# Attention and feed-forward layer on eight cores: two of three "no low part" flags are made by VectorE alone

## The chip, the cores and the metric

The kernel runs on one Trainium2 chip, the same program on each of its 8 cores, each with one element of the batch. A core has TensorE (matrix products, PE in the profile; its weight loads are the row PEld), VectorE (DVE), ScalarE (ACT), GpSimd (POOL) and SyncE (SP, here the queue of all DMAs). The metric is the device time of the slowest core in microseconds, median over executions.

## What is computed

A transformer layer: a layer norm, then attention and a gated feed-forward part of the same input, both added to x.

```
xn = layernorm(x)                                   # x: (8, 512, 512), one (512, 512) per core
q, k, v = xn @ Wq.T, xn @ Wk.T, xn @ Wv.T           # 16 heads of 128
q, k = rope(q), rope(k)
y = softmax(causal(q @ k.T * scale)) @ v
attn = (y / 3) @ Wo.T
hdn = silu((xn @ gate_w.T) * gate_s) * ((xn @ up_w.T) * up_s)    # 1408 hidden columns
ffn = (hdn @ down_w.T) * down_s
out = x + attn + ffn
```

gate_w, up_w and down_w hold whole numbers from -1 to 1.

## The kernel before

**Products in parts.** TensorE multiplies rounded operands (type fp32r), so each operand is split: a high part (rounded copy, made by ScalarE) and a low part (the rest, made by GpSimd or VectorE). A product takes three passes, low x high, high x low, high x high (`products`, L229). For the feed-forward weights the low part can be zero everywhere; then the pass with the weights' low part may be left out, and a group of 12 matmuls becomes one of 8. The kernel does not assume this, it finds out while it runs.

**The flags.** For each of the 33 feed-forward weight tiles (11 hidden tiles j, each with gate, up and down) `low_part_size` writes one column of `lo_size` [128 x 33]: the largest absolute low part in each partition (VectorE, L995) or the sum of absolute low parts (ScalarE, L842). There are three flags: flag 0 stands for the first 3 columns (tile 0), flag 1 for the first 18 (tiles 0 to 5), flag 2 for all 33. Before the change every flag is made in the same way. `any_low_part` (VectorE): waits for the sizes, takes the largest of each partition (`lo_largest`, L1002), and turns it to 1.0 or 0.0 (`lo_any`, L1004). `count_low_parts` of TensorE (L645): a matmul of lo_any with a column of ones adds the 128 partitions up, into one number in a PSUM bank that is free at this time (`p_flag`). `count_low_parts` of VectorE (L1009): writes the integer `no_low`, 1 where that number is zero. TensorE's sequencer waits for it, loads it into a register (L714, L740, L745) and branches (L715, L741, L746) to a body with or without the low passes.

**The order around flags 1 and 2.** Each engine runs its instructions in the order in which they are written. TensorE, from the end of attention on: the four output projections of the last group of heads (`project_out(G - 1, t)`, banks p_v and p_o in turn, 12 matmuls each), the matmul of flag 1, `down(0)` (8 matmuls, banks p_sc and p_y), the branch on flag 1 (L740, L741), then `first_tiles`: gate_up(1), gate_up(2), down(1), gate_up(3), down(2), gate_up(4), down(3), gate_up(5), the matmul of flag 2, down(4). Then the branch on flag 2 (L745, L746) and `other_tiles`: gate_up(6), down(5), gate_up(7), down(6) and so on to the end. A gate_up(j) is two groups of 8, into p_q and p_k for an even j, into p_v and p_o for an odd one.

VectorE at flag 1: the last splits, `any_low_part(1)`, `count_low_parts(1)`, add_out (which adds the last output projection to acc; gate_up(1) waits for it before it takes the bank). At flag 2: the last two sizes, `any_low_part(2)`, gated(5) (the product of silu and up, L1113), `count_low_parts(2)`, and the split of hidden tile 5. ScalarE and VectorE make the silu, the product and its parts of each hidden tile (L817, L1113, L828, L1082); down(j) waits for them.

```
            def first_tiles(full):
                for j in range(J_EARLY, J_FIRST):
                    gate_up(j, full)
                    if J_EARLY < j < J_FIRST - 1:
                        down(j - 1, full)
                pe.wait_ge(silu_done, J_FIRST - 1)
                count_low_parts(2)
                down(J_FIRST - 2, full)
```

Of the kernel before, what the change touches and what calls it, by code (L numbers as in the profile page):

```python
# [11 lines left out]
ALU = mybir.AluOpType  # L12
# [2 lines left out]
F32R = mybir.dt.float32r  # L15
I32 = mybir.dt.int32
AX_X = mybir.AxisListType.X

CORES = 8
P = 128  # L20
# [7 lines left out]
J = INTER // P  # L28
# [51 lines left out]
J_EARLY, J_FIRST = 1, 6  # L80
FLAGS = 3
# [90 lines left out]
def units_at(point):  # L172
    return [u for u in range(len(UNITS)) if POINT[u] == point]
# [64 lines left out]
def build(nc, x_dram, w_dram, ffns_dram, down_dram, const_dram, out):  # L238
    x_tiles = x_dram.rearrange("(t p) d -> t p d", p=P)
    out_tiles = out.rearrange("(t p) d -> t p d", p=P)  # L240
    with ExitStack() as ctx:
        def sb(name, shape, dt=F32):
            return ctx.enter_context(nc.sbuf_tensor(name, shape, dt))

        def ps(name):
            return ctx.enter_context(nc.psum_tensor(name, [P, 512], F32))

        def sem(name):
            return ctx.enter_context(nc.semaphore(name))
# [26 lines left out]
        ones = sb("ones", [P, 1])  # L276
        lo_size = sb("lo_size", [P, 3 * J])
        lo_largest = sb("lo_largest", [P, FLAGS])
        lo_any = sb("lo_any", [P, FLAGS])
        no_low = sb("no_low", [1, FLAGS], I32)  # L280


# [15 lines left out]
        p_qk = [ps("p_q"), ps("p_k")]  # L298
# [13 lines left out]
        def gate_up_banks(j):  # L312
            return (p_v, p_o) if j % 2 else p_qk


        p_flag = [p_qk[0], gate_up_banks(0)[0], gate_up_banks(J_FIRST)[0]]

        x_in = [sem(f"x_in{t}") for t in range(TT)]
        tables_in = sem("tables_in")
# [6 lines left out]
        warm_set = sem("warm_set")  # L326
# [17 lines left out]
        lo_size_dve, lo_size_act = sem("lo_size_dve"), sem("lo_size_act")  # L344
        lo_all_done, lo_any_done = sem("lo_all_done"), sem("lo_any_done")
        lo_summed, lo_counted = sem("lo_summed"), sem("lo_counted")
        gate_done, up_done, silu_done = sem("gate_done"), sem("up_done"), sem("silu_done")
        hid_done, hid_hi, hid_lo = sem("hid_done"), sem("hid_hi"), sem("hid_lo")
        down_done, tile_done = sem("down_done"), sem("tile_done")
# [51 lines left out]
        def lo_units(point, engine):  # L401
            return [u for u in units_at(point) if LO_ON[u] == engine]
# [39 lines left out]
        def _(pe):  # L442
# [193 lines left out]
            def down(j, full):  # L636
                wait_hidden(j)
                for t in range(TT):
                    mm = down_tile(j, t, full)
                mm.then_inc(down_done, 1)  # L640

            def count_low_parts(flag):

                pe.wait_ge(lo_any_done, flag + 1)
                pe.matmul(p_flag[flag][0:1, 0:1], lo_any[:, flag:flag + 1], ones[:],  # L645
                          start=True, stop=True).then_inc(lo_summed, 1)

            def first_tiles(full):
                for j in range(J_EARLY, J_FIRST):
                    gate_up(j, full)  # L650
                    if J_EARLY < j < J_FIRST - 1:
                        down(j - 1, full)

                pe.wait_ge(silu_done, J_FIRST - 1)
                count_low_parts(2)
                down(J_FIRST - 2, full)

            def other_tiles(full):
# [42 lines left out]
            for s in range(H):  # L701
                g, t = divmod(s, HG)
                scores(s)
                if s < H - 1:
                    project(s + 1, 0)
                    project(s + 1, 1)
                else:


                    pe.wait_ge(const_set, 2)  # L710
                    count_low_parts(0)
                    project_out(g - 1, t, range(HG - 1))
                    pe.wait_ge(lo_counted, 1)
                    early_clear = pe.value_load(no_low[0:1, 0:1], min_val=0, max_val=1)  # L714
                    with pe.If(early_clear):  # L715
                        gate_up(0, False)
                    with pe.Else():
                        gate_up(0, True)
                transpose_probs(s)
                if g + 1 < G:  # L720
                    values(g + 1, t)
                elif s < H - 1:
                    project_out(g - 1, t)
                else:
                    project_out(g - 1, t, range(HG - 1, HG))
                attend(s)
                if 0 < g < G - 1:
                    project_out(g - 1, t)
            for t in range(TT):
                project_out(G - 1, t)  # L730

            pe.wait_ge(silu_done, 1)
            count_low_parts(1)
            with pe.If(early_clear):
                down(0, False)
            with pe.Else():
# [239 lines left out]
        def _(dve):  # L976
# [14 lines left out]
            def low_part_size(i):  # L991

                u = FFN0 + i
                dve.wait_ge(w_lo[LO_ON[u]], nth(u))
                nc.vector.reduce_max(lo_size[:, i:i + 1], w_part(u, LO).bitcast(F32), axis=AX_X,  # L995
                                     apply_absolute_value=True).then_inc(lo_size_dve, 1)

            def any_low_part(flag):
                n = FLAG_SIZES[flag]
                dve.wait_ge(lo_size_dve, SIZE_ON[:n].count("dve"))  # L1000
                dve.wait_ge(lo_size_act, SIZE_ON[:n].count("act"))
                nc.vector.reduce_max(lo_largest[:, flag:flag + 1], lo_size[:, 0:n], axis=AX_X).then_inc(lo_all_done, 1)  # L1002
                dve.wait_ge(lo_all_done, flag + 1)
                nc.vector.tensor_scalar(lo_any[:, flag:flag + 1], lo_largest[:, flag:flag + 1], 0.0, None,  # L1004
                                        ALU.is_gt).then_inc(lo_any_done, 1)

            def count_low_parts(flag):
                dve.wait_ge(lo_summed, flag + 1)
                nc.vector.tensor_scalar(no_low[:, flag:flag + 1], p_flag[flag][0:1, 0:1], 0.0, None,  # L1009
                                        ALU.is_equal).then_inc(lo_counted, 1)  # L1010

            def statistics(t):
# [119 lines left out]


            nc.vector.memset(y[:, 0, HI, 0, 0:2 * P].bitcast(F32), 0.0).then_inc(warm_set, 1)
            first = lo_units(START, "dve")
            statistics(0)
            variance(0)
# [31 lines left out]
            for s in range(H):  # L1169
                g, t = divmod(s, HG)  # L1170
                masked_max(s)
                if s == H - 1:
                    count_low_parts(0)
                invert(s, 0)
                if s:
                    split_y(s - 1)
                invert(s, 1)
                if s > HG:

                    add_out(*divmod(s - 1 - HG, TT))  # L1180
                if s:
                    split_units(3 * (s - 1) + C)
                else:
                    split_v(0, 3)
                    for u in first[4:]:
                        split_w(u)
                if s == H - 2:
                    low_part_size(first_sizes[1])
                if s < H - 1:
                    times_cos(0, s + 1)  # L1190
                    split_units(3 * s + A)
                    rope(0, s + 1)
                    times_cos(1, s + 1)
                    split_probs(s, [0])
                    rope(1, s + 1)
                    split_probs(s, [1, 2])
                    split_qk(0, s + 1)
                    split_qk(1, s + 1)
                    if s == H - 2:
                        low_part_size(first_sizes[2])  # L1200
                    split_units(3 * s + B)
                else:
                    for i in first_sizes[3:6]:
                        low_part_size(i)
                    split_units(3 * s + A)
                    dve.wait_ge(scales_in, 32)
                    gated(0)
                    split_probs(s, [0, 1, 2])
                    add_out(g - 1, t)
                    split_hidden(0)  # L1210
                if g + 1 < G:
                    split_v(g + 1, t)
                if s == H - 3:
                    low_part_size(first_sizes[0])
                if s == H - 2:
                    any_low_part(0)
            split_y(H - 1)

            units = lo_units(3 * (H - 1) + C, "dve")
            for t in range(TT - 1):  # L1220
# [2 lines left out]
                add_out(G - 1, t)  # L1223
                for u in share(units, t, TT - 1):
                    split_w(u)
            any_low_part(1)
            count_low_parts(1)
            add_out(G - 1, TT - 1)
            split_tail(J_EARLY - 1)
            for j in range(J_EARLY, J_FIRST - 1):  # L1230
# [2 lines left out]
                split_tail(j)  # L1233
                for i in share(sizes[len(first_sizes):], j - J_EARLY, J_FIRST - 1 - J_EARLY):
                    low_part_size(i)
            any_low_part(2)
            gated(J_FIRST - 1)
            count_low_parts(2)
            split_hidden(J_FIRST - 1)
            for j in range(J_FIRST, J):  # L1240
                gated(j)
# [55 lines left out]
```

## Time and profile before

| | |
|---|---|
| time, median of 3 runs | 330.52 us (330.3 to 360.02) |
| the profiled execution | 331.47 us, its span 329.8 us on the slowest core |
| spans of the eight cores | 327.2 to 329.8 us |
| TensorE busy | 322.1 us (98%) |
| VectorE, ScalarE, GpSimd busy | 222.4, 209.9, 170.7 us (67, 64, 52%) |
| DMA | 28.41 MB, mean 86 GB/s |

The span runs from the first to the last instruction of the slowest core, and every time in the rows counts from its start. In a row of the order of time stand the start, the duration, the engine, the line, the operation, out<-in, the shapes and how many instructions are put together; in brackets the idle time of the engine before it and who ended it. Matmuls are pipelined, so that a group's duration reaches into the next group: the distance of two starts is what a group takes.

### The profile page before, as it was taken

How to read it: one execution, taken by the hardware profiler on the slowest of the kernel's cores; microseconds unless marked ns; L12 is line 12 of the kernel's file. 1: busy time of each engine (PE TensorE's matmuls, PEld its weight loads, DVE VectorE, ACT ScalarE, POOL GpSimd, SP SyncE). 2: the span in 40 equal slices, each digit the busy share in tenths (PEclk: the TensorE clock that was granted, in tenths of full speed). 3: DMA queues.
4: the chain of work that ended last, by engine and by line, in shares of the span. 5: the costliest groups of instructions: out<-in, count | busy, mean ns of one | idle time of the engine just before them, and what ended most of it. 6: DMA issues, size and time to landing. Idle time of an engine off the chain costs nothing.

```text
span 329.8 us, 4884 instructions; the slowest of 8 cores (327.2 to 329.8 us)
## 1 busy us (share of the span) xinstructions
PE 322.1 (98%) x1635; PEld 275.1 (83%) x1635; DVE 222.4 (67%) x478; ACT 209.9 (64%) x457; POOL 170.7 (52%) x179
## 2 busy tenths in 40 slices
PE   8899999999999999999999999999999999999994
PEld 8788888888888888888888888888888878878883
DVE  5677858569966665859475656789999955551343
ACT  3458768679856564869464648698888766652320
POOL 3536565566855354487554545788977541310004
PEclk9999999999999999999999999999999999999998
DMA  7823321022640102135302020546546355100003
GB/s 198 236 77 95 99 64 38 29 64 66 189 127 3 67 0 64 34 95 159 98 0 66 2 63 9 149 102 192 135 129 191 101 168 172 32 0 2 0 1 132
DMA packets 15595, 28.41 MB, mean 86 GB/s; under 512 B 1872, under 2 KB 1872, under 8 KB 15568
## 3 DMA queue, kind: packets, MB, share of 16 engines
q1 hardware_dynamic: 15568, 28.07, 29.3%
q8 instruction: 15, 0.25, 0.3%
q14 instruction: 12, 0.10, 0.1%
HBM read 27.01 MB, written 1.05 MB: 85 GB/s over the span
## 4 chain that ended last, share of the span: by engine, by line
PE 81%; issue 11%; DMA 3%; POOL 2%; SPq 1%; ACT 1%; POOLq 0%; DVE 0%; ACTq 0%; DVEq 0%
PE p_v L234 14%; PE p_q L234 14%; PE p_k L234 13%; PE p_o L234 13%; PE p_y L595 9%; PE p_sc L565 8%; PE p_sc L577 5%; DMA w_stage<-in_w 3%; PE p_sc L559 1%; PE p_y L234 1%; PE p_sc L234 1%; POOL w_ring L922 1%; POOL acc L972 1%; PE p_y L504 1%; PE p_v L504 1%
## 5 line engine op out<-in xcount | busy, mean ns | idle before, releaser
L922 POOL TENSOR_TENSOR w_ring<-w_stage,w_ring 128x512 fp32r<-128x512 f32 x58 | 74.2, 1299 | 53.8 <-ACT w_ring L767 53.1
L940 POOL TENSOR_TENSOR swap<-swap,sin 64x512 f32<-64x512 f32 x32 | 41.2, 1288 | 29.2 <-ACT swap L784 29.0
L767 ACT ACTIVATE w_ring<-w_stage 128x512 fp32r<-128x512 f32 x84 | 48.4, 628 | 10.7 <-DMA w_stage<-in_w 10.5
L935 POOL TENSOR_SCALAR probs<-probs,inv_sum 128x512 f32<-128x512 f32 (+1 forms) x64 | 37.6, 606 | 30.2 <-DVE inv_sum L1068 30.2
L794 ACT ACTIVATE probs<-probs,neg_max 128x512 f32<-128x512 f32 (+1 forms) x64 | 35.2, 553 | 27.3 <-DVE neg_max L1061 27.3
L234 PE MATMUL p_q<-xt,w_ring 128*128 128x512 f32 x204 | 49.6, 391 | 0.0
L234 PE MATMUL p_k<-xt,w_ring 128*128 128x512 f32 x204 | 49.2, 389 | 0.0
L234 PEld LDWEIGHTS p_k<-xt,w_ring 128*128 128x128 f32 x204 | 38.3, 188 | 8.0
L1061 DVE CUSTOM_DVE_ANT_0 probs<-p_sc,mask 128x512 f32<-128x512 f32 (+2 forms) x48 | 24.7, 556 | 28.2 <-PE p_sc L565 28.2
L234 PEld LDWEIGHTS p_q<-xt,w_ring 128*128 128x128 f32 x204 | 37.2, 188 | 7.2
L234 PE MATMUL p_o<-w_ring,y 128*128 128x512 f32 x156 | 38.4, 395 | 0.0
L234 PE MATMUL p_v<-w_ring,xt 128*128 128x512 f32 x144 | 35.9, 398 | 0.0
L595 PEld LDWEIGHTS p_y<-probs_t,v 128*128 128x128 f32 x192 | 31.1, 188 | 3.1
L234 PEld LDWEIGHTS p_o<-w_ring,y 128*128 128x128 f32 x156 | 28.4, 188 | 5.3
L595 PE MATMUL p_y<-probs_t,v 128*128 128x512 f32 (+2 forms) x192 | 32.3, 317 | 0.0
L234 PEld LDWEIGHTS p_v<-w_ring,xt 128*128 128x128 f32 x144 | 26.2, 188 | 5.0
L565 PE MATMUL p_sc<-qk 128*128 128x512 f32 (+2 forms) x144 | 28.2, 340 | 0.0
L565 PEld LDWEIGHTS p_sc<-qk 128*128 128x128 f32 x144 | 24.9, 188 | 2.6
L1082 DVE TENSOR_TENSOR probs_t<-p_sc,probs_t 128x384 fp32r<-128x384 f32 (+1 forms) x48 | 27.0, 589 | 0.0
L979 DVE TENSOR_TENSOR w_ring<-w_stage,w_ring 128x512 fp32r<-128x512 f32 x26 | 25.6, 995 | 0.3 <-ACT w_ring L767 0.3
L802 ACT ACTIVATE probs_t<-p_sc 128x384 fp32r<-128x384 f32 (+1 forms) x48 | 23.6, 536 | 0.6 <-PE p_sc L577 0.2
L1072 DVE TENSOR_TENSOR p_q<-p_q,cos 64x512 f32<-64x512 f32 x16 | 11.0, 690 | 16.3 <-ACT swap L784 16.2
(147 smaller groups left out, 513.3 us busy)
## 6 DMA issues: line engine op xcount, KB each, us to landing
w_stage<-in_w SPq DMA_DIRECT2D x96, 256.0 KB, 2.9
acc<-in_x SPq DMA_DIRECT2D x4, 256.0 KB, 4.8
out<-acc SPq DMA_DIRECT2D x4, 256.0 KB, 2.6
mask<-in_w SPq DMA_DIRECT2D x1, 256.0 KB, 9.9
down_s<-in_down_s SPq DMA_DIRECT2D x1, 256.0 KB, 3.3
cos<-in_const SPq DMA_DIRECT2D x1, 128.0 KB, 7.2
sin<-in_const SPq DMA_DIRECT2D x1, 128.0 KB, 9.8
gu_s<-in_ffns SPq DMA_DIRECT2D x1, 11.0 KB, 4.0
```

The source lines that it names most:

```text
L234: mm = pe.matmul(out, w(a), x(b), start=start and i == 0, stop=stop and i == len(passes) - 1)
L565: mm = pe.matmul(p_sc[bank][:, at:at + width], qk[:, 0, q_part, i * P:(i + 1) * P], qk[:, 1, k_part, 0:width], start=q_part == LO, stop=k_ ...
L595: mm = pe.matmul(p_y[:, j * P:], v[:, g % 2, v_part, j, h * DH:(h + 1) * DH], probs_t[:, p_part, cols], start=j == first and v_part == LO, ...
L767: nc.scalar.activation(w_part(u, HI), staged(u), ACT.Copy).then_inc(w_hi, 1)
L794: nc.scalar.activation(probs[:, cols], probs[:, cols], ACT.Exp, bias=neg_max[:, r:r + 1], scale=-1.0, accum_out=row_sum[:, r:r + 1]).then_ ...
L802: nc.scalar.activation(probs_t[:, HI, cols], p_sc[bank][:, 0:width], ACT.Copy).then_inc(pt_hi, 1)
L922: nc.gpsimd.tensor_tensor(w_part(u, LO), staged(u), w_part(u, HI).bitcast(F32), ALU.subtract).then_inc(w_lo["pool"], 1)
L935: nc.gpsimd.tensor_scalar(probs[:, cols], probs[:, cols], inv_sum[:, r:r + 1], 1.0, ALU.mult, ALU.mult).then_inc(prob_done, 1)
L940: nc.gpsimd.tensor_tensor(swap[0:2 * ROT, c], swap[0:2 * ROT, c], sin[:], ALU.mult).then_inc(qk_sin[c], 1)
L979: nc.vector.tensor_tensor(w_part(u, LO), staged(u), w_part(u, HI).bitcast(F32), ALU.subtract).then_inc(w_lo["dve"], 1)
L1061: nc.vector.tensor_tensor_reduce(out=probs[:, score_cols(i)], in0=p_sc[bank][:, at:at + width], in1=added, scale=-SCALE, scalar=3.0e38, op ...
L1082: nc.vector.tensor_tensor(to, bank, hi.bitcast(F32), ALU.subtract).then_inc(signal, 1)
```

## The change

Flag 0 keeps its way through TensorE. Flags 1 and 2 are made by `fold_low_parts` on VectorE: four copies bring the four groups of 32 partitions of lo_size beside each other into partitions 0 to 31 (`lo_quarters`), a maximum over them gives one number for each of 32 partitions in column 0 of `lo_block`, a 32x32 transpose puts these into one row (`lo_row`), a maximum over that row gives one number (`lo_max`), and the last instruction writes no_low. Each step but the copies waits for the step before. The rest of lo_block is set to zero once, at the start. TensorE's matmuls of flags 1 and 2 are gone, and its waits ahead of them; what it waits for before the register is loaded (`lo_counted`) is the same.

```
@@ buffers
-        lo_any = sb("lo_any", [P, FLAGS])
+        lo_any = sb("lo_any", [P, 1])
+        lo_quarters = sb("lo_quarters", [P // 4, 4, 3 * J])
+        lo_block = sb("lo_block", [P // 4, P // 4])
+        lo_row = sb("lo_row", [P // 4, P // 4])
+        lo_max = sb("lo_max", [1, 1])
@@ TensorE, first_tiles
-                pe.wait_ge(silu_done, J_FIRST - 1)
-                count_low_parts(2)
                 down(J_FIRST - 2, full)
@@ TensorE, behind the last project_out
-            pe.wait_ge(silu_done, 1)
-            count_low_parts(1)
             with pe.If(early_clear):
                 down(0, False)
@@ VectorE
+            def fold_low_parts(flag):
+
+                n, turn = wait_sizes(flag), flag - 1
+                for q in range(4):
+                    nc.vector.tensor_copy(lo_quarters[:, q, 0:n],
+                                          lo_size[q * P // 4:(q + 1) * P // 4, 0:n]).then_inc(lo_quartered, 1)
+                dve.wait_ge(lo_quartered, 4 * turn + 4)
+                nc.vector.reduce_max(lo_block[:, 0:1], lo_quarters[:, :, 0:n], axis=AX_XY).then_inc(lo_folded, 1)
+                dve.wait_ge(lo_folded, 3 * turn + 1)
+                nc.vector.transpose(lo_row[:], lo_block[:]).then_inc(lo_folded, 1)
+                dve.wait_ge(lo_folded, 3 * turn + 2)
+                nc.vector.reduce_max(lo_max[:], lo_row[0:1, :], axis=AX_X).then_inc(lo_folded, 1)
+                dve.wait_ge(lo_folded, 3 * turn + 3)
+                nc.vector.tensor_scalar(no_low[:, flag:flag + 1], lo_max[:], 0.0, None,
                                         ALU.is_equal).then_inc(lo_counted, 1)
@@ VectorE, start
             nc.vector.memset(y[:, 0, HI, 0, 0:2 * P].bitcast(F32), 0.0).then_inc(warm_set, 1)
+            nc.vector.memset(lo_block[:], 0.0).then_inc(warm_set, 1)
+            dve.wait_ge(warm_set, 2)
@@ VectorE, flag 1
-            any_low_part(1)
-            count_low_parts(1)
+            fold_low_parts(1)
             add_out(G - 1, TT - 1)
@@ VectorE, flag 2
-            any_low_part(2)
+            fold_low_parts(2)
             gated(J_FIRST - 1)
-            count_low_parts(2)
             split_hidden(J_FIRST - 1)
```

VectorE's order at flag 1, before the change (L1106 is add_out, L979 a low part of a weight tile):

```order
L1106 SCALAR_TENSOR_TENSOR acc<-p_o,acc 128x512
L979 TENSOR_TENSOR qk<-w_stage,qk 128x512
L1002 TENSOR_REDUCE lo_largest<-lo_size 128x1
L1004 TENSOR_SCALAR lo_any<-lo_largest 128x1
L1009 TENSOR_SCALAR no_low<-p_q 1x1
L1106 SCALAR_TENSOR_TENSOR acc<-p_v,acc 128x512
```

and with the change (add_out is L1125 here):

```order
L1125 SCALAR_TENSOR_TENSOR acc<-p_o,acc 128x512
L979 TENSOR_TENSOR qk<-w_stage,qk 128x512
L1019 COPY lo_quarters<-lo_size 32x18 x4
L1022 TENSOR_REDUCE lo_block<-lo_quarters 32x1
L1024 STREAM_TRANSPOSE lo_row<-lo_block 32x32
L1026 TENSOR_REDUCE lo_max<-lo_row 1x1
L1028 TENSOR_SCALAR no_low<-lo_max 1x1
L1125 SCALAR_TENSOR_TENSOR acc<-p_v,acc 128x512
```

Three instructions, the third of which reads what TensorE wrote, became eight that read only SBUF; their neighbours stay.

VectorE's order at flag 2, before (L1113 on p_o is gated(5), L1082 the rest of hidden tile 5):

```order
L995 TENSOR_REDUCE lo_size<-w_ring 128x1 x2
L1002 TENSOR_REDUCE lo_largest<-lo_size 128x1
L1004 TENSOR_SCALAR lo_any<-lo_largest 128x1
L1113 SCALAR_TENSOR_TENSOR p_o<-p_o,gu_s,swap 128x512
L1009 TENSOR_SCALAR no_low<-p_q 1x1
L1082 TENSOR_TENSOR y<-p_o,y 128x512
```

and with the change (gated is L1132, the rest L1101):

```order
L995 TENSOR_REDUCE lo_size<-w_ring 128x1 x2
L1019 COPY lo_quarters<-lo_size 32x33 x4
L1022 TENSOR_REDUCE lo_block<-lo_quarters 32x1
L1024 STREAM_TRANSPOSE lo_row<-lo_block 32x32
L1026 TENSOR_REDUCE lo_max<-lo_row 1x1
L1028 TENSOR_SCALAR no_low<-lo_max 1x1
L1132 SCALAR_TENSOR_TENSOR p_o<-p_o,gu_s,swap 128x512
L1101 TENSOR_TENSOR y<-p_o,y 128x512
```

no_low stood behind gated(5) and now stands ahead of it, with all of the fold.

TensorE's order at flag 2 before (the body with low parts is shown, where a group counts 12, 9 and 3; p_v and p_o are gate_up(5), p_sc and p_y are down(4), p_q is gate_up(6)):

```order
L234 MATMUL p_v<-xt,w_ring 128x512 x12
L234 MATMUL p_o<-xt,w_ring 128x512 x12
L645 MATMUL p_q<-ones,lo_any 1x1
L234 MATMUL p_sc<-w_ring,y 128x512 x9
L234 MATMUL p_y<-w_ring,y 128x512 x3
L755 UNCONDITIONAL_BRANCH
L234 MATMUL p_q<-xt,qk 128x512 x12
```

and with the change (the products are L235):

```order
L235 MATMUL p_v<-xt,w_ring 128x512 x12
L235 MATMUL p_o<-xt,w_ring 128x512 x12
L235 MATMUL p_sc<-w_ring,y 128x512 x9
L235 MATMUL p_y<-w_ring,y 128x512 x3
L755 UNCONDITIONAL_BRANCH
L235 MATMUL p_q<-xt,qk 128x512 x12
```

The one-column matmul is gone; down(4) follows gate_up(5) directly. At flag 1 it is the same.

## Rows read from the trace of the kernel before

**Rows 1.** The page: its head, and busy time by engine (part 1)

```profile
span 329.8 us, 4884 instructions; the slowest of 8 cores (327.2 to 329.8 us)
PE 322.1 (98%) x1635; PEld 275.1 (83%) x1635; DVE 222.4 (67%) x478; ACT 209.9 (64%) x457; POOL 170.7 (52%) x179
```

**Rows 2.** Waits of TensorE: waiter <- releaser, us in total, times, longest

```profile
PE p_y L504 <- ACT w_ring L767: 1.6, 1, 1.6
PE p_o L450 <- DVE y L1134: 1.3, 1, 1.3
```

**Rows 3.** Order of time, TensorE: round flag 1, and a stretch without a flag

```profile
262.35 2.88 PE L234 MATMUL p_o<-w_ring,y 128*128 128x512 f32 x12
265.07 2.88 PE L234 MATMUL p_v<-w_ring,y 128*128 128x512 f32 x12
...
269.95 1.99 PE L234 MATMUL p_v<-xt,w_ring 128*128 128x512 f32 x8
...
277.22 1.52 PE L234 MATMUL p_sc<-w_ring,y 128*128 128x512 f32 x6
...
279.03 1.98 PE L234 MATMUL p_v<-xt,v 128*128 128x512 f32 x8
```

**Rows 4.** Order of time, TensorE, round flag 2 and the branch behind it

```profile
289.91 1.98 PE L234 MATMUL p_v<-xt,w_ring 128*128 128x512 f32 x8
291.73 1.98 PE L234 MATMUL p_o<-xt,w_ring 128*128 128x512 f32 x8
293.63 0.19 PE L645 MATMUL p_q<-ones,lo_any 128*1 128x1 f32 x2
...
295.69 2.06 PE L234 MATMUL p_q<-xt,qk 128*128 128x512 f32 x8
297.59 1.99 PE L234 MATMUL p_k<-xt,qk 128*128 128x512 f32 x8
299.41 1.52 PE L234 MATMUL p_sc<-w_ring,y 128*128 128x512 f32 x6
```

**Rows 5.** Order of time, TensorE's weight loads, the same stretch

```profile
291.50 1.77 PEld L234 LDWEIGHTS p_o<-xt,w_ring 128*128 128x128 f32 x8
...
295.62 1.70 PEld L234 LDWEIGHTS p_q<-xt,qk 128*128 128x128 f32 x8 [0.19 <-issue]
```

**Rows 6.** Order of time, VectorE, at flag 2

```profile
293.10 0.19 DVE L1002 TENSOR_REDUCE lo_largest<-lo_size 128x1 f32<-128x33 f32 x1 [0.82 <-ACT mask L842]
293.32 0.15 DVE L1004 TENSOR_SCALAR lo_any<-lo_largest 128x1 f32<-128x1 f32 x1
293.81 0.76 DVE L1113 SCALAR_TENSOR_TENSOR p_o<-p_o,gu_s,swap 128x512 f32<-128x512 f32 x1 [0.34 <-PE p_o L234]
294.48 0.14 DVE L1009 TENSOR_SCALAR no_low<-p_q 1x1 int32<-1x1 f32 x1
295.23 0.69 DVE L1082 TENSOR_TENSOR y<-p_o,y 128x512 fp32r<-128x512 f32 x1 [0.62 <-ACT y L828]
```

**Rows 7.** The line of flag 2's branch, TensorE's sequencer: ns min/median/max, start

```profile
L746 PEldq COMPARE_BRANCH  x1: 63/63/63, 295.3 to 295.3; - x1
```

**Rows 8.** Instructions on lo_largest and lo_size: ns min/median/max, first and last start, forms

```profile
L1002 DVE TENSOR_REDUCE lo_largest<-lo_size x3: 158/168/188, 245.9 to 293.1; 128x1 f32<-128x3 f32 x1, 128x1 f32<-128x18 f32 x1, 128x1 f32<-128x33 f32 x1
...
L995 DVE TENSOR_REDUCE lo_size<-w_ring x14: 666/677/686, 232.6 to 291.6; 128x1 f32<-128x512 f32 x14
```

**Rows 9.** Order of time, VectorE, at flag 1

```profile
266.48 0.17 DVE L1002 TENSOR_REDUCE lo_largest<-lo_size 128x1 f32<-128x18 f32 x1
...
268.11 0.15 DVE L1009 TENSOR_SCALAR no_low<-p_q 1x1 int32<-1x1 f32 x1 [1.28 <-PE p_q L645]
268.19 0.67 DVE L1106 SCALAR_TENSOR_TENSOR acc<-p_v,acc 128x512 f32<-128x512 f32 x1
```

**Rows 10.** Order of time, GpSimd and ScalarE: the last low part, the last size

```profile
290.88 1.35 POOL L922 TENSOR_TENSOR w_ring<-w_stage,w_ring 128x512 fp32r<-128x512 f32 x1 [4.08 <-ACT w_ring L767]
...
292.26 0.63 ACT L842 ACTIVATE mask<-w_ring 128x512 f32<-128x512 f32 x1 [0.85 <-POOL w_ring L922]
```

**Rows 11.** Order of time, VectorE, at the start

```profile
3.76 0.69 DVE L1014 BATCH_NORM_STATS2 stats<-acc 128x6 f32<-128x512 f32 x1 [2.56 <-DMA acc<-in_x]
```

More of the change, by code:

```diff
@@ L17 @@
 AX_X = mybir.AxisListType.X
+AX_XY = mybir.AxisListType.XY
 CORES = 8
@@ L313, in gate_up_banks @@
             return (p_v, p_o) if j % 2 else p_qk
-        p_flag = [p_qk[0], gate_up_banks(0)[0], gate_up_banks(J_FIRST)[0]]
         x_in = [sem(f"x_in{t}") for t in range(TT)]
@@ L346, in build @@
         lo_summed, lo_counted = sem("lo_summed"), sem("lo_counted")
+        lo_quartered, lo_folded = sem("lo_quartered"), sem("lo_folded")
         gate_done, up_done, silu_done = sem("gate_done"), sem("up_done"), sem("silu_done")
@@ L640, in down, with count_low_parts @@
                 mm.then_inc(down_done, 1)
[L642 to L646, printed above, removed]
+            def count_low_parts():
+                pe.wait_ge(lo_any_done, 1)
+                pe.matmul(p_qk[0][0:1, 0:1], lo_any[:], ones[:], start=True, stop=True).then_inc(lo_summed, 1)
             def first_tiles(full):
@@ L710, in _ @@
                     pe.wait_ge(const_set, 2)
-                    count_low_parts(0)
+                    count_low_parts()
                     project_out(g - 1, t, range(HG - 1))
@@ L996, in low_part_size, with wait_sizes @@
                                      apply_absolute_value=True).then_inc(lo_size_dve, 1)
-            def any_low_part(flag):
+            def wait_sizes(flag):
                 n = FLAG_SIZES[flag]
@@ L1001, in any_low_part, with count_low_parts @@
                 dve.wait_ge(lo_size_act, SIZE_ON[:n].count("act"))
[L1002 to L1009, printed above, removed]
+                return n
+            def any_low_part():
+                n = wait_sizes(0)
+                nc.vector.reduce_max(lo_largest[:, 0:1], lo_size[:, 0:n], axis=AX_X).then_inc(lo_all_done, 1)
+                dve.wait_ge(lo_all_done, 1)
+                nc.vector.tensor_scalar(lo_any[:], lo_largest[:, 0:1], 0.0, None, ALU.is_gt).then_inc(lo_any_done, 1)
+            def count_low_parts():
+                dve.wait_ge(lo_summed, 1)
+                nc.vector.tensor_scalar(no_low[:, 0:1], p_qk[0][0:1, 0:1], 0.0, None,
+                                        ALU.is_equal).then_inc(lo_counted, 1)
+            def fold_low_parts(flag):
[11 more added lines that the diff above has]
+                nc.vector.tensor_scalar(no_low[:, flag:flag + 1], lo_max[:], 0.0, None,
                                         ALU.is_equal).then_inc(lo_counted, 1)
@@ L1172, in _ @@
                 if s == H - 1:
-                    count_low_parts(0)
+                    count_low_parts()
                 invert(s, 0)
@@ L1215, in _ @@
                 if s == H - 2:
-                    any_low_part(0)
+                    any_low_part()
             split_y(H - 1)
```

## The prediction

> **What bounds the kernel now.** I read the page first. TensorE is busy for 98% of the span, VectorE for 67% [rows 1]: the kernel is bound by TensorE, and an edit is worth what it takes out of TensorE's row of matmuls or puts into it. The waits of TensorE say that this row has two holes that another engine ends, 1.6 and 1.3 us, both at lines of the start [rows 2]; the flags are none of them. So I went to TensorE's order of time round each flag.
>
> A stretch without a flag gives the price list: a group of 12 matmuls takes 2.72 us (262.35 to 265.07), a down product of 8 takes 1.81 us (277.22 to 279.03), a gate or up product of 8 takes 1.82 us (289.91 to 291.73) [rows 3, 4]. At flag 1 the two one-column matmuls stand between project_out's last group and down(0). From 265.07 to 269.95 pass 4.88 us, where 2.72 + 1.81 = 4.53 would do: flag 1 costs TensorE **0.35 us** [rows 3]. At flag 2, from 291.73 to 295.69, 3.96 us pass where 1.82 + 1.81 = 3.63 would do: **0.33 us** [rows 4]. The small matmuls and what they hold up are in these numbers together.
>
> Behind flag 2 is a third piece. The first group of the branched-to code takes 1.90 us (295.69 to 297.59) against 1.82, and its weight load starts at 295.62 after 0.19 us of "issue" [rows 4, 5], only 0.07 us ahead of its matmul, where elsewhere the load leads by 0.23 us (291.50 and 291.73) [rows 4, 5]. That is the branch: VectorE ends no_low at 294.48 + 0.14 = 294.62 [rows 6], TensorE's sequencer then loads the register, and its branch is at 295.3 for 0.06 us [rows 7]; 1.00 us after no_low the first weight load is there. So **the second branch is already just late**, by 0.08 us, and the time at which flag 2 is known sets the end from here on.
>
> **The change, part by part.**
>
> *TensorE.* Two matmuls per flag go, and two waits. Gain 0.35 us at flag 1 and, if the branch would not mind, 0.33 + 0.08 at flag 2. Nothing behind flag 1 eats its 0.35: TensorE's list of waits has none there [rows 2]. What stands ahead of flag 2 follows TensorE, so it all shifts early together, and I keep the old clock and compare differences.
>
> *VectorE, the fold.* Eight instructions replace three. No row has a copy between partition groups or a 32x32 transpose, so I bound them by small neighbours. A reduce costs 0.158, 0.168 and 0.188 us for 3, 18 and 33 elements, and a tensor_scalar 0.15 us [rows 8]; a reduce of 512 takes 0.68 [rows 8], hence about 1 ns an element over 0.155. A dependent instruction starts 0.03 us behind the end of its forerunner (293.10 + 0.19, then 293.32) [rows 6]. Flag 2: copy of 33, 0.18; reduce of 4 x 33 = 132, 0.155 + 0.135 = 0.29; transpose of 32 columns, 0.19 (as a reduce of 33); reduce of 32, 0.19; tensor_scalar on one partition, 0.14 [rows 6]. The open point is how closely the copies follow each other. Independent instructions overlap here: 268.11 with 0.15, next at 268.19 [rows 9], a pitch of 0.08 to 0.10. Held until the one before has ended, it is 0.18 + 0.03 = 0.21. Fold of flag 2 (D): 3 x 0.10 + 0.18 = 0.48 or 3 x 0.21 + 0.18 = 0.81 for the copies, then 0.03 + 0.29 + 0.03 + 0.19 + 0.03 + 0.19 + 0.03 + 0.14 = 0.93. That is **D = 1.41 to 1.74 us**. If the transpose cost as much as a 512-column operation, 0.68 [rows 8], it is 1.9 to 2.23. I take 1.74: each copy reads another group of 32 partitions than the one before it, and no row shows such a pair overlapping.
>
> A rule of the Trainium skill speaks to this ("VectorE: DVE Perf Modes", section "Two Vector instructions with no wait between them"): an instruction whose input starts in another quadrant than the last read of that memory starts only when every earlier Vector instruction has finished. By it the copies are held and D is 1.74; the overlap in the rows of this trace would give 1.41. The same page (section "The three transpose paths") has 311 ns for a 128x128 bf16 transpose; with that in place of 0.19 an estimate of D would be 1.86.
>
> *Flag 2's branch.* The fold starts when the last lo_size is there, 293.10 [rows 6]. That size comes from ScalarE, which waits for GpSimd's low part, which waits for ScalarE's split [rows 10]; ScalarE does that split behind its part of gate(4)'s tile, which TensorE paces: so the start keeps its distance to TensorE. The fold ends at 293.10 + D. Before, the three steps with the trip through TensorE ended at 294.62, after **1.52 us**. TensorE, 0.33 us earlier, wants its weight load at 295.69 - 0.33 - 0.23 = 295.13; before, a load 0.16 late (a lead of 0.07 in place of 0.23) cost only 0.08, so 0.08 of it is free and 295.21 will do. That needs D = 295.21 - 1.00 - 293.10 = 1.11 us; no end of my range is that short. So TensorE waits for the branch, and what flag 2 gives is not 0.41 but 1.52 - D: at D = 1.74 a **loss of 0.22 us**.
>
> *Flag 1's branch.* The fold has 18 columns: copies 3 x 0.20 + 0.17 = 0.77, then 0.03 + 0.23 + 0.03 + 0.19 + 0.03 + 0.19 + 0.03 + 0.14 = 0.87, in all 1.64 us from 266.48, ending at 268.12, before it was 268.26 [rows 9]. With the same 1.00 us the weight load can come at 269.12; TensorE wants it at 269.95 - 0.35 - 0.23 = 269.37. 0.25 us to spare: the gain of 0.35 stands. The fold takes the place of 1.28 us that VectorE sat idle for TensorE [rows 9], and the add_out queued behind it starts at 268.2 as before; gate_up(1) needs its 0.67 us by 269.6, which has 0.7 us of cover.
>
> *What queues behind fold 2.* gated(5) started at 293.81 and now starts near 294.84, 1.0 us later. ScalarE's split of it and VectorE's rest follow, ending at 295.92 + 1.0 = 296.9 [rows 6]; down(5), the first that reads them, runs at 299.41 [rows 4]. Cover 2.5 us: costs nothing.
>
> *The start.* One memset more (32x32) and a wait on it. VectorE idles for 2.56 us there, until x lands [rows 11]: nothing.
>
> **Sum**: -0.35 + 0.22 = -0.13 us. In the profiled execution, span 329.8 [rows 1] and 331.47 with what lies around it, that gives 331.3; it lies 0.95 above the median of the runs shown, 330.52, so on that scale 330.39. About 330.4.
>
> **Rivals.**
> *A, the copies overlap* (or any D up to 1.6): -0.35 - (1.52 - 1.41) = -0.46 us, 330.1; at the very best, D of 1.11 or less, it is -0.35 - 0.41 = -0.76, 329.8. For it: every pair of independent VectorE rows overlaps. Against: none of these pairs changes its partitions.
> *B, slower: the fold becomes the bound.* Its place is flag 2's branch, from D = 1.52 + 0.35 = 1.87 on the kernel is slower than before. With held copies and a transpose at 0.68, D is 2.23 and costs 0.71; fold 1 would end at 268.61, its branch late by 0.24. Together -0.35 + 0.71 + 0.24 = +0.6 us, 331.1. For it: no row prices the transpose. Against: it has 32 columns only, and small rows cost 0.14 to 0.19.
> *C, the change doesn't do what it says*: the fold yields a wrong flag and TensorE takes the bodies with low parts. Each tile's 24 matmuls become 36; 12 x 0.227 (1.81 / 8) = 2.7 us for ten tiles, 27 us, 358. Against: an all-zero lo_size folds to zero by every step.
> *D, nothing to see*: the spans of the eight cores of one execution differ by 2.6 us (327.2 to 329.8) [rows 1], and each term above is smaller. It is no case beside the others: it widens the range.
>
> **How the numbers follow.** Forecast (D 1.6 to 1.87, -0.3 to 0): 0.5. A: 0.33. B: 0.15. C: 0.02. A measurement of this kernel tells about 2% (6.6 us) from no change, so only C leaves "same". With 329.8 and 331.1 as the ends of A and B, and half a microsecond on either side for what D shows between executions, the range is 329.3 to 331.7. Chances: faster 0.01, same 0.97, slower 0.02.
>
> **What would show it.** TensorE from project_out's last group to gate_up(1): 4.53 us, not 4.88. VectorE from the first copy of flag 2 to the end of no_low: 1.74. The four copies at a pitch of 0.21. TensorE's weight loads idle for "issue" behind the second branch, 0.19 + 0.33 + 0.22 = 0.74 us, where there are 0.19 now [rows 5]. gated(5) a microsecond later, and no wait at down(5). Wrong it would be if the branch were not late by that (then its lead is not the fixed 1.00 us), if the transpose stood out, or if a new wait of TensorE appeared in the first tiles.

## The result, and the profile after

The changed kernel is **slower by 0.4%**: 332.23 us against 330.91, medians over 35 executions of each; the ratio is 1.0040, 95% interval 1.0030 to 1.0049, which is 1.0 to 1.6 us. Some executions of either kernel (9 and 10 of the 35) ran in a slower state, at 350 us and more, and the ratio is of the others. The prediction had 330.4 (329.3 to 331.7), a tenth faster. No step of it allowed for 1.3 us.

The head of the page, against [rows 1], and part 1:

```profile
span 330.8 us, 4886 instructions; the slowest of 8 cores (327.9 to 330.8 us)
PE 322.1 (97%) x1631; PEld 274.6 (83%) x1631; DVE 226.9 (69%) x489; ACT 210.1 (64%) x457; POOL 170.7 (52%) x179
```

TensorE works 322.1 us as before and the span is 1.0 us longer, so what was added is standing still. (The two slowest cores are not the same one, and they also differ in their waits at the start; what the change costs is read at the flags below.) VectorE is busy for 4.5 us more, where the folds were costed at 3.4 us against some 0.95 us of the old steps, 2.4 us more. The waits of TensorE, against [rows 2], say where:

```profile
PE p_v L235 <- DVE acc L1125: 1.7, 1, 1.7
PE p_o L455 <- DVE lo_block L1154: 1.3, 1, 1.3
```

The second is the wait at the start that was there before, with a new name (the memset of lo_block took 0.085 us of VectorE's idle time). The first is new. TensorE's order of time at flag 1, against [rows 3] (group of project_out, down(0), gate_up(1)):

```profile
264.70 2.88 PE L235 MATMUL p_v<-w_ring,y 128*128 128x512 f32 x12
267.42 1.52 PE L235 MATMUL p_sc<-w_ring,y 128*128 128x512 f32 x6
268.78 0.61 PE L235 MATMUL p_y<-w_ring,y 128*128 128x512 f32 x2
271.05 2.08 PE L235 MATMUL p_v<-xt,w_ring 128*128 128x512 f32 x8 [1.65 <-DVE acc L1125]
272.97 1.99 PE L235 MATMUL p_o<-xt,w_ring 128*128 128x512 f32 x8
```

The small matmuls are gone and down(0) follows at once (264.70 to 267.42 is 2.72), as forecast. But TensorE then stands idle for 1.65 us ahead of gate_up(1); this is called the hole from here on. From 264.70 to 271.05 pass 6.35 us, where [rows 3] have 4.88 and the forecast 4.53. VectorE at that place, against [rows 9]:

```profile
266.11 2.84 DVE L1019 COPY lo_quarters<-lo_size 32x18 f32<-32x18 f32 x4
268.99 0.22 DVE L1022 TENSOR_REDUCE lo_block<-lo_quarters 32x1 f32<-32x72 f32 x1
269.24 0.20 DVE L1024 STREAM_TRANSPOSE lo_row<-lo_block 32x32 f32<-32x32 f32 x1
269.47 0.17 DVE L1026 TENSOR_REDUCE lo_max<-lo_row 1x1 f32<-1x32 f32 x1
269.68 0.14 DVE L1028 TENSOR_SCALAR no_low<-lo_max 1x1 int32<-1x1 f32 x1
269.75 0.67 DVE L1125 SCALAR_TENSOR_TENSOR acc<-p_v,acc 128x512 f32<-128x512 f32 x1
```

Four copies of 18 numbers take 2.84 us; 0.77 were forecast. Everything behind them is as costed, the transpose at 0.20 too. The fold takes 3.71 us (266.11 to 269.82) and not 1.64. Two of the copies, seen alone:

```profile
266.30 1.20 DVE L1019 COPY lo_quarters<-lo_size 32x18 f32<-32x18 f32 x1
...
267.53 1.22 DVE L1019 COPY lo_quarters<-lo_size 32x18 f32<-32x18 f32 x1
```

and GpSimd's order of time over the same stretch:

```profile
266.18 1.29 POOL L922 TENSOR_TENSOR probs_t<-w_stage,probs_t 128x512 fp32r<-128x512 f32 x1 [3.95 <-ACT probs_t L767]
267.42 1.30 POOL L922 TENSOR_TENSOR v<-w_stage,v 128x512 fp32r<-128x512 f32 x1
```

The first copy began before GpSimd did (266.11 and 266.18) and takes 0.16. The second ends at 267.50, 0.03 us behind the end of GpSimd's first low part (267.47); the third ends at 268.75, 0.03 us behind its second (268.72); the fourth takes 0.17. On seven of the eight cores two copies wait like that and the fold takes 3.66 to 3.83 us; on core 2 one does, and it takes 2.63.

Flag 2, VectorE, against [rows 6]; GpSimd is idle here:

```profile
294.29 0.78 DVE L1019 COPY lo_quarters<-lo_size 32x33 f32<-32x33 f32 x4 [0.82 <-ACT mask L842]
295.11 0.28 DVE L1022 TENSOR_REDUCE lo_block<-lo_quarters 32x1 f32<-32x132 f32 x1
295.42 0.20 DVE L1024 STREAM_TRANSPOSE lo_row<-lo_block 32x32 f32<-32x32 f32 x1
295.65 0.17 DVE L1026 TENSOR_REDUCE lo_max<-lo_row 1x1 f32<-1x32 f32 x1
295.86 0.14 DVE L1028 TENSOR_SCALAR no_low<-lo_max 1x1 int32<-1x1 f32 x1
```

The fold takes 1.71 us (294.29 to 296.00), where 1.74 was forecast. TensorE and its weight loads behind it, against [rows 4, 5]:

```profile
292.93 1.98 PE L235 MATMUL p_o<-xt,w_ring 128*128 128x512 f32 x8
...
297.04 2.08 PE L235 MATMUL p_q<-xt,qk 128*128 128x512 f32 x8 [0.32 <-issue]
298.96 1.99 PE L235 MATMUL p_k<-xt,qk 128*128 128x512 f32 x8
```

```profile
297.00 1.68 PEld L235 LDWEIGHTS p_q<-xt,qk 128*128 128x128 f32 x8 [0.71 <-issue]
```

The first weight load comes 1.00 us behind no_low (296.00 to 297.00), as before, and its idle time is 0.71 us, where 0.74 was forecast. From 292.93 to 298.96 it is 6.03 us against 5.86 in [rows 4]: flag 2 costs 0.17 us.

On this core it adds up to 1.47 at flag 1, 0.10 for a first group of 1.92 in place of 1.82, and 0.17 at flag 2: 1.7 us. It has the longest hole of the eight cores (0.52 to 1.65 us, median 1.42); the executions measured say 1.3.

### The profile page after: what moved, and what is told of

It reads as the page before. It is cut to its first block, busy times and chain, and to the rows that moved or that the text cites. A ratio compares the mean times of both kernels' runs of the same rounds, so it can differ in the third digit from the quotient of the medians.

```text
span 330.8 us, 4886 instructions; the slowest of 8 cores (327.9 to 330.8 us)
## 1 busy us (share of the span) xinstructions
PE 322.1 (97%) x1631; PEld 274.6 (83%) x1631; DVE 226.9 (69%) x489; ACT 210.1 (64%) x457; POOL 170.7 (52%) x179
## 4 chain that ended last, share of the span: by engine, by line
PE 80%; issue 11%; DMA 3%; DVE 2%; POOL 2%; SPq 1%; ACT 0%; POOLq 0%; ACTq 0%; DVEq 0%
PE p_q L235 14%; PE p_k L235 13%; PE p_v L235 13%; PE p_o L235 13%; PE p_y L600 9%; PE p_sc L570 8%; PE p_sc L582 5%; DMA acc<-in_x 3%; PE p_sc L564 1%; PE p_y L235 1%; DVE lo_quarters L1019 1%; POOL w_ring L922 1%; POOL acc L972 1%; PE p_y L509 1%; PE p_v L509 1%
## 5 line engine op out<-in xcount | busy, mean ns | idle before, releaser
L235 PE MATMUL p_q<-xt,w_ring 128*128 128x512 f32 x204 | 49.6, 391 | 0.0
L235 PE MATMUL p_k<-xt,w_ring 128*128 128x512 f32 x204 | 49.2, 389 | 0.0
L235 PEld LDWEIGHTS p_k<-xt,w_ring 128*128 128x128 f32 x204 | 38.3, 188 | 8.0
L235 PEld LDWEIGHTS p_q<-xt,w_ring 128*128 128x128 f32 x204 | 37.2, 188 | 7.2
L235 PE MATMUL p_o<-w_ring,y 128*128 128x512 f32 x156 | 38.4, 395 | 0.0
L235 PE MATMUL p_v<-w_ring,xt 128*128 128x512 f32 x144 | 35.9, 398 | 0.0
L235 PEld LDWEIGHTS p_o<-w_ring,y 128*128 128x128 f32 x156 | 28.4, 188 | 5.3
L235 PEld LDWEIGHTS p_v<-w_ring,xt 128*128 128x128 f32 x144 | 26.2, 188 | 5.0
L1101 DVE TENSOR_TENSOR probs_t<-p_sc,probs_t 128x384 fp32r<-128x384 f32 (+1 forms) x48 | 27.0, 590 | 0.0
L979 DVE TENSOR_TENSOR w_ring<-w_stage,w_ring 128x512 fp32r<-128x512 f32 x26 | 25.6, 995 | 0.3 <-ACT w_ring L767 0.3
```

Source lines behind the costliest of these rows:

```text
L235: mm = pe.matmul(out, w(a), x(b), start=start and i == 0, stop=stop and i == len(passes) - 1)
L979: nc.vector.tensor_tensor(w_part(u, LO), staged(u), w_part(u, HI).bitcast(F32), ALU.subtract).then_inc(w_lo["dve"], 1)
L1101: nc.vector.tensor_tensor(to, bank, hi.bitcast(F32), ALU.subtract).then_inc(signal, 1)
```

## The experiments

**Which flag costs it.** Two kernels fold one flag each and leave the other to TensorE.

```
 e1_fold_flag1_only: flag 2 as before
-            fold_low_parts(2)
+            any_low_part(2, 1)
             gated(J_FIRST - 1)
+            count_low_parts(2, 1)
 e2_fold_flag2_only: flag 1 as before
-            fold_low_parts(1)
+            any_low_part(1, 1)
+            count_low_parts(1, 1)
```

> Flag 1 is folded on VectorE as in the changed kernel, flag 2 is made by TensorE as before. Theory P (a copy from SBUF to SBUF cannot run beside a GpSimd instruction and waits for its end): two or three of flag 1's four copies take about 1.2 us again, no_low of flag 1 comes 3.1 to 3.7 us after the fold's start, TensorE stands 1.2 to 1.7 us ahead of gate_up(1); the kernel is 1.1 to 1.5 us slower than before, nearly all of the change's loss. Rival Q (the fold of flag 2, which is on the branch that was already late, makes the loss): flag 1 alone gains 0.35 us.

> Flag 2 is folded, flag 1 is made by TensorE as before. Theory P: GpSimd is idle at flag 2, the copies take 0.17 us each at a pitch of 0.20, the fold takes 1.71 us, TensorE's branch comes 0.2 us later than before; the kernel is 0.1 to 0.3 us slower than before (within the noise). Rival Q: 1.0 us or more slower. Rival F (the first fold of a program is slow, whatever runs beside it, since its instructions are met for the first time): two copies of 1.2 us at flag 2 now.

Flag 1 alone: 1.0033 (1.0020 to 1.0045), 1.1 us slower. The line of its copies (ns min/median/max, first and last start):

```profile
L1025 DVE COPY lo_quarters<-lo_size x4: 157/659/1219, 266.5 to 268.1; 32x18 f32<-32x18 f32 x4
```

Flag 2 alone: 1.0000 (0.9985 to 1.0015), and these copies are the first of their program:

```profile
L1025 DVE COPY lo_quarters<-lo_size x4: 170/172/174, 292.6 to 293.2; 32x33 f32<-32x33 f32 x4
```

So the loss is flag 1's, and it is not that of an instruction met for the first time.

**The operation or the place.** The copies are written as maxima over an axis of one element: the same tiles and partition groups, another operation.

```
-                    nc.vector.tensor_copy(lo_quarters[:, q, 0:n],
-                                          lo_size[q * P // 4:(q + 1) * P // 4, 0:n]).then_inc(lo_quartered, 1)
+                    nc.vector.reduce_max(lo_quarters[:, q, 0:n],
+                                         lo_size[q * P // 4:(q + 1) * P // 4, 0:n].unsqueeze(2),
+                                         axis=AX_X).then_inc(lo_quartered, 1)
```

> As the changed kernel, but each of the four copies is written as a maximum over an axis of one element: same tiles, same partition groups, another operation. Theory P (it is the copy's way of reading SBUF that GpSimd locks out; the reduces of this kernel keep 0.67 to 0.69 us whatever GpSimd does): four instructions of 0.16 to 0.19 us at a pitch of 0.2 in both folds, flag 1's fold 1.65 us, no wait of TensorE at gate_up(1); 0.1 us faster than before, 1.3 to 1.5 us faster than the changed kernel. Rival X (moving data from one group of 32 partitions to another stalls beside GpSimd, whatever the operation): 1.2 us instructions stay at flag 1 and the time is the changed kernel's.

1.0006 (0.9991 to 1.0021) of the kernel before: the loss is gone, while the tenth of a gain that was expected can't be told from nothing. VectorE and GpSimd at flag 1, slowest core:

```profile
267.00 0.73 DVE L1019 TENSOR_REDUCE lo_quarters<-lo_size 32x18 f32<-32x18 f32 x4
267.77 0.22 DVE L1023 TENSOR_REDUCE lo_block<-lo_quarters 32x1 f32<-32x72 f32 x1
268.02 0.20 DVE L1025 STREAM_TRANSPOSE lo_row<-lo_block 32x32 f32<-32x32 f32 x1
...
268.46 0.14 DVE L1029 TENSOR_SCALAR no_low<-lo_max 1x1 int32<-1x1 f32 x1
```

```profile
267.03 1.29 POOL L922 TENSOR_TENSOR probs_t<-w_stage,probs_t 128x512 fp32r<-128x512 f32 x1 [3.92 <-ACT probs_t L767]
268.28 1.30 POOL L922 TENSOR_TENSOR v<-w_stage,v 128x512 fp32r<-128x512 f32 x1
```

Four instructions that move the same data between the same partitions run in 0.73 us, all but the first 0.03 of it beside one GpSimd instruction of 1.29, and the transpose and the scalar step keep 0.20 and 0.14 us beside GpSimd too. The fold takes 1.60 us on every core. TensorE goes from the last output projection to gate_up(1) in 4.53 us (265.59 to 270.12), without a hole. Rival X falls: it is the copy.

**What TensorE waits for.** The list of waits names the add_out behind the fold. If so, it helps to put it ahead.

```
-            fold_low_parts(1)
             add_out(G - 1, TT - 1)
+            fold_low_parts(1)
```

> As the changed kernel, but at flag 1 the add_out is ahead of the fold. Theory B (TensorE stands at flag 1's branch, which needs no_low): the fold starts 0.6 us or more later beside GpSimd's second and third low part, no_low is later, TensorE's hole ahead of gate_up(1) is 0.2 to 0.8 us longer than in the changed kernel (1.65 on its slowest core). Rival A (TensorE waits for the add_out queued behind the fold, as the list of waits names it): the hole closes, 1 us or more faster than the changed kernel.

1.0083 (1.0060 to 1.0105, four executions): another 1.4 us slower than the changed kernel. On its slowest core add_out ended at 267.70 and the hole ahead of gate_up(1) is still there, 0.3 us longer, now with the branch's name on it:

```profile
PE p_v L235 <- issue: 2.0, 1, 2.0
```

So it is the branch, through no_low; add_out had only been the later of two semaphores that the list could see. In the changed kernel this reads the same way: add_out ends at 269.75 + 0.67 = 270.42, the branch is at 270.8, the matmuls at 271.05. Over the eight cores the holes are 1.67 to 2.59 us, median 2.03, against 1.42: 0.6 us more, in the range that was expected. The 1.4 us of the whole kernel are not. The stretches of the slowest core hold the rest (columns: us, busy time of PE, PEld, DVE, ACT and POOL, granted clock, DMA share, GB/s):

```profile
268.62:270.75 2.13, 0.17 (x1) 0.03 (x1) 1.96 (x7) 0.61 (x1) 1.27 (x1) 1.00 0.32 109
270.75:273.12 2.37, 2.37 (x8) 1.87 (x9) 1.57 (x3) 0.63 (x1) 0.00 (x0) 0.80 0.27 78
273.12:276.10 2.98, 2.98 (x10) 2.35 (x9) 0.00 (x0) 0.69 (x1) 0.00 (x0) 0.59 0.92 190
276.10:279.73 3.63, 3.63 (x17) 3.00 (x16) 2.04 (x3) 2.47 (x7) 1.30 (x1) 1.00 0.55 159
```

Behind a stretch of 2.13 us in which TensorE worked for 0.17, the granted clock is 0.80 and then 0.59, that is, for most of it the lower level of 1.2 GHz; gate_up(1) takes 5.35 us and not 3.64. It fell so on cores 1, 2, 5 and 6 of this run, behind holes of 1.89, 2.39, 2.19 and 1.97 us, and stayed at 1.00 on cores 0, 3, 4 and 7, behind holes of 1.67, 1.88, 2.08 and 2.59, and behind the holes of all eight cores of the changed kernel. So the length of the hole alone does not decide it; what does was not tried.

**Doses of GpSimd where it was idle.** Behind its last low part GpSimd gets work beside flag 2's fold, on tables no longer in use: two products, or five memsets.

```
+            for i in range(2):
+                nc.gpsimd.tensor_tensor(cos[:], sin[:], sin[:], ALU.mult).then_inc(busy_done, 1)
+                pool.wait_ge(busy_done, i + 1)
 or
+            for i in range(5):
+                nc.gpsimd.memset(cos[:], 0.0).then_inc(busy_done, 1)
+                pool.wait_ge(busy_done, i + 1)
```

> As the changed kernel, plus two GpSimd products of two SBUF tiles (64x512, about 1.29 us each, results unused) right behind its last low part, so that they run beside flag 2's fold, where GpSimd was idle. Theory P (the copies wait for the end of the GpSimd instruction that runs): flag 2's copies no longer take 0.17 us; one waits out the rest of the first product (0.3 to 0.6 us), another the second one (up to 1.3 us); the fold grows from 1.71 to between 2.2 and 3.6 us, and TensorE's hole behind the branch by as much. The reduces, the transpose and the scalar step keep their 0.14 to 0.28 us. Rival G (flag 1's copies are slow for where they stand, not for GpSimd): flag 2 stays at 1.71 us.

> As the run before, but with five GpSimd memsets of 64x512 instead of the products: GpSimd only writes SBUF, in shorter instructions. If any GpSimd instruction locks the copies out, each copy of flag 2 waits out the rest of one memset (0.2 to 0.5 us each instead of 0.17, the fold 0.3 us or more over 1.71). If only GpSimd's reading of SBUF does, the copies keep 0.17 us and the fold 1.71.

With the products, flag 2's copies in the slowest core:

```profile
L1025 DVE COPY lo_quarters<-lo_size x4: 170/176/905, 295.1 to 296.5; 32x33 f32<-32x33 f32 x4
```

One copy of 0.91 us, ending 0.03 us behind the second product, a fold of 2.44 to 2.45 in place of 1.71 on all eight cores, TensorE idle for 1.1 us at the branch in place of 0.3. (The products took 1.03 and 1.06 us and not 1.29.) With the memsets:

```profile
L1025 DVE COPY lo_quarters<-lo_size x4: 208/546/546, 293.9 to 295.3; 32x33 f32<-32x33 f32 x4
```

```profile
L972 POOL MEMSET cos<- x5: 519/520/521, 293.0 to 295.3; 64x512 f32 x5
```

Three copies of 0.546 us beside memsets of 0.520: each ends 0.03 us behind a memset's end, so a copy now waits once for each. The memsets themselves are not held up: one starts every 0.577 us, before the copies as beside them. The fold takes 2.87 us on every core. So it needs no reading by GpSimd; an instruction that only writes SBUF does it. (The expectation that the later steps of the fold keep their times beside GpSimd was not tried by these two: GpSimd was through before they began.) Each of the two ran once, in 334.02 and 333.83 us, where the kernel before had a median of 331.62.

**The dose taken away.** At flag 1 the low parts of that time are given to VectorE, behind the fold; the copies stay as they are.

```
+    if point == TAIL and turn < TAIL_FIRST:
+        return "dve"
     if point == START or point >= 3 * (H - 1):
         return ("pool", "dve")[turn % 2]
```

> As the changed kernel with its copies as they are, but the three low parts that GpSimd made round flag 1's fold are made by VectorE behind the fold, so GpSimd is idle there. Theory P: the same four copies now take 0.16 us at a pitch of 0.19, flag 1's fold 1.6 to 1.65 us instead of 2.6 to 3.8, TensorE goes from the last output projection to gate_up(1) in 4.53 us; the kernel is 1.2 to 1.5 us faster than the changed one and within 0.3 us of the kernel before. If GpSimd is not the cause, the 1.2 us copies stay.

```profile
265.76 0.75 DVE L1018 COPY lo_quarters<-lo_size 32x18 f32<-32x18 f32 x4
...
267.24 0.14 DVE L1027 TENSOR_SCALAR no_low<-lo_max 1x1 int32<-1x1 f32 x1
```

The four copies of the changed kernel in 0.75 us in place of 2.84, a fold of 1.62 us on every core, TensorE from the last projection (264.36) to gate_up(1) (268.89) in 4.53 us:

```profile
264.36 2.88 PE L234 MATMUL p_v<-w_ring,y 128*128 128x512 f32 x12
...
268.89 1.98 PE L234 MATMUL p_v<-xt,w_ring 128*128 128x512 f32 x8
```

No instruction of GpSimd runs between 262 and 272 us. The ratio is 0.9996 (0.9980 to 1.0012). That is the proof by removal: with GpSimd idle the change costs nothing that these executions could tell from zero.

**The pitch of the copies.** All four copies read the first 32 partitions, so flags 1 and 2 leave out the low parts in the other 96; the pitch is the distance of two starts.

```
                     nc.vector.tensor_copy(lo_quarters[:, q, 0:n],
-                                          lo_size[q * P // 4:(q + 1) * P // 4, 0:n]).then_inc(lo_quartered, 1)
+                                          lo_size[0:P // 4, 0:n]).then_inc(lo_quartered, 1)
```

> As the changed kernel, but all four copies read the first 32 partitions of lo_size; the other three groups are left out of flags 1 and 2. If the pitch of 0.20 us at flag 2 comes from the change of partition group (each copy held until the one before has ended), it is now 0.07 to 0.10 us and flag 2's fold 1.35 to 1.45 us; if a copy is always run alone, pitch and 1.71 us stay. At flag 1 theory P still expects copies of about 1.2 us, as GpSimd runs the same low parts; if the stall needs reads from other partition groups, flag 1's fold takes 1.3 to 1.7 us.

```profile
291.72 0.43 DVE L1019 COPY lo_quarters<-lo_size 32x33 f32<-32x33 f32 x4 [0.82 <-ACT mask L842]
```

0.43 us for four copies of 0.16 each, a pitch of 0.09, against 0.78 at a pitch of 0.20; the fold of flag 2 is 1.36. So the 0.20 came from the change of partition group. At flag 1 my expectation missed by half: on five cores no copy waited (fold 1.26 us), and on three cores one did and took 1.26 to 1.27 us (fold 2.37). Copies that began ahead of GpSimd's instruction or up to 0.04 us behind its start did not wait; the three that waited had begun 0.06 to 0.08 us behind it. So the wait needs no change of partition group, but four copies in 0.4 us give GpSimd fewer chances to get in between. (This kernel ran once, in 330.84 us.)

**Two versions without a copy.** Four maxima over the columns, one for each partition group, and the maximum of the four.

```
-                    nc.vector.tensor_copy(lo_quarters[:, q, 0:n],
-                                          lo_size[q * P // 4:(q + 1) * P // 4, 0:n]).then_inc(lo_quartered, 1)
+                    nc.vector.reduce_max(lo_quarters[:, q, 0:1], lo_size[q * P // 4:(q + 1) * P // 4, 0:n],
+                                         axis=AX_X).then_inc(lo_quartered, 1)
-                nc.vector.reduce_max(lo_block[:, 0:1], lo_quarters[:, :, 0:n], axis=AX_XY).then_inc(lo_folded, 1)
+                nc.vector.reduce_max(lo_block[:, 0:1], lo_quarters[:, :, 0:1], axis=AX_XY).then_inc(lo_folded, 1)
```

One uses it for flag 1 alone, and at flag 2 writes TensorE's count ahead of gated(5); the other uses it for both flags.

> Flag 1 is folded without any copy: four maxima over the 18 columns, one for each group of 32 partitions, written beside each other, then the maximum of these, transpose, maximum, no_low. Flag 2 goes through TensorE as before, but VectorE writes its no_low ahead of gated(5). Theory P: four reduces of 0.17 us at a pitch of 0.20 beside GpSimd, flag 1's fold 1.5 to 1.6 us, no wait of TensorE: 0.35 us gained there; no_low of flag 2 comes 0.6 us earlier than before and TensorE's first group behind the branch takes 1.82 instead of 1.90 us: 0.08 gained. Together 0.4 us faster than before (ratio 0.9987), at the edge of what 5 rounds can tell. Rival: the earlier count at flag 2 makes gated(5) late and something waits for it; then no gain or a loss of some tenths.

> Both flags are folded with four maxima in place of the copies and no copy at all. Flag 1's fold 1.53 us as in the run with this fold at flag 1 alone; flag 2's fold 1.55 to 1.6 us against 1.52 of TensorE's way, so no_low of flag 2 comes 0.05 us later than before and TensorE waits for the branch as before. Expected -0.35 + 0.05 = -0.3 us against before (ratio 0.999), a little behind the version that leaves flag 2 to TensorE with its no_low ahead of gated(5).

The first, in TensorE's order of time at flag 2:

```profile
290.98 1.98 PE L235 MATMUL p_o<-xt,w_ring 128*128 128x512 f32 x8
...
294.96 1.99 PE L235 MATMUL p_q<-xt,qk 128*128 128x512 f32 x8
296.78 1.98 PE L235 MATMUL p_k<-xt,qk 128*128 128x512 f32 x8
```

Its branch is no longer late (1.82 us for the first group, not 1.90), and flag 1 takes 4.53 us (264.69 to 269.22). The ratio, 0.9992 (0.9973 to 1.0010), holds the 0.4 us expected and zero as well. The second measured 0.9983 (0.9967 to 0.9998): faster than the kernel before by 0.1 to 1.1 us, and so than the changed one, with a fold of 1.53 us at flag 1 and 1.60 at flag 2. Which of the two is better is open; their intervals overlap, and the rows give 0.43 us to the first and 0.27 to the second (0.35 less 0.08).

## Why the prediction was wrong

**The step that failed** is the one on flag 1's branch, in its first term: "copies 3 x 0.20 + 0.17 = 0.77". It measured 2.84 us on the slowest core. The price of a copy had been bounded by small neighbours that are reduces and scalar steps, and by how closely instructions of VectorE follow each other; both bounds look at VectorE alone. What ran on GpSimd in those 1.6 us was not asked. The copies waited for the end of GpSimd's instruction: shown by its removal, by two doses, and by the same move written as a reduce. By the runs the rule is: the copy from SBUF to SBUF waits; the reduce, the transpose and the scalar step (on one element) don't. The Trainium skill has this in "SBUF — State Buffer", section "SBUF: two separate sides": one pair of ports is shared, as an exclusive lock held for a whole instruction, between GpSimd and those VectorE instructions that run in a 2-port mode, or that have two inputs in SBUF while GpSimd reads SBUF. The copies of 0.546 us against memsets of 0.520 and the 0.03 us between the ends at flag 1 agree with the first of these, and the rows below with the second.

The trace of the kernel before had already shown such a wait, in rows that the prediction did not read. VectorE's low part of a weight tile (L979) subtracts one SBUF tile from another. GpSimd and VectorE of the slowest core:

```profile
258.34 2.55 POOL L922 TENSOR_TENSOR w_ring<-w_stage,w_ring 128x512 fp32r<-128x512 f32 x2 [5.17 <-ACT w_ring L767]
260.44 1.00 DVE L979 TENSOR_TENSOR w_ring<-w_stage,w_ring 128x512 fp32r<-128x512 f32 x1
...
263.16 0.68 DVE L979 TENSOR_TENSOR w_ring<-w_stage,w_ring 128x512 fp32r<-128x512 f32 x1
```

With GpSimd idle the subtraction takes 0.68 us. Begun beside GpSimd it takes 1.00 and ends 0.55 us behind GpSimd's instruction (261.44 and 260.89), and over the whole execution it takes up to 1.78. The same 0.55 us stand on each of the eight cores, while the reduces of L995, as long and on one SBUF tile, keep 0.67 to 0.69 us beside GpSimd. So the copy is not the only operation that waits: in this kernel the subtraction of two SBUF tiles does too.

Point by point:

- **Flag 1 costs TensorE 0.35 us, and the gain stands**: the 0.35 is right (4.53 us with a fold of 1.60, 1.62 and 1.53), but the cover of 0.25 us behind it was not enough for a fold of 3.71. What the fold was late by went straight into TensorE.
- **Flag 2 costs 1.52 - D, and D = 1.74**: right. D was 1.71 on eight cores, weight load 1.00 us behind no_low, idle time 0.71 for 0.74. The loss there was 0.17 on the page's core, by 0.22 forecast.
- **The copies are held at a pitch of 0.21**: right (0.20), and for the reason taken; with one partition group it was 0.09. The Trainium skill's rule on the start quadrant ("VectorE: DVE Perf Modes", section "Two Vector instructions with no wait between them") agrees.
- **The transpose**: taken at 0.19, measured 0.20, so the long end of the range (0.68) was needlessly wide.
- **No wait at down(5), nothing at the start**: right.
- **Rival B** had the right shape, a fold that becomes the bound, with 0.15. But its cause was the price of the transpose and its place flag 2. The place was flag 1, whose larger cover made it look safe.
- **The sum** missed by one term of 2.07 us (3.71 less 1.64), of which 0.25 fell into the cover; the 1.82 left is what TensorE took longer than forecast (6.35 less 4.53).
- Two slips without effect: the 0.15 us of the tensor_scalar stands in rows 6 and 9 and not in rows 8, and half a microsecond above 331.1 is 331.6, where the range has 331.7.

## What to carry to other kernels

Before an SBUF-to-SBUF copy, or an operation on two SBUF tiles, goes onto VectorE on a path with little cover, read what GpSimd does in that stretch: each of these copies, 0.16 us alone, took up to 1.30 us beside GpSimd, and beside short memsets three in a row waited once each. A maximum over an axis of one element moves the same data without that wait. And where a branch or a flag is late, compare all its semaphores and the sequencer's branch by their times: the name in a list of waits is the last one that the list could see.

## What was not expected of the hardware

A GpSimd memset that reads nothing holds VectorE's copies up as a product does (0.546 us for 0.172). The clock of TensorE fell behind a hole of 1.97 us, to 0.80 of full speed over 2.37 us and 0.59 over the next 2.98, and cost 1.7 us, some five times what the hole had grown by; four cores of that execution did not show it, one of them behind a hole of 2.59 us. At flag 1 the way from no_low to the first weight load was not the fixed 1.00 us of flag 2: where TensorE stood waiting it took 0.90 to 1.20 us, differing between cores of one execution. Why was not tried.
